# A four-layer graph network's front stage: mean and norm factor of each row read from PSUM, two transposes in one bank

## What was changed

The sum of each row (`mean`, `umean`) is written to PSUM bank 5 instead of SBUF. The factor that ScalarE leaves in SBUF is copied by VectorE to columns of the same bank (`factor`, `ufactor`), and the scaling instruction reads it there, behind a semaphore on the copy. So four two-input instructions of a group (`cent`, `hh`, `ucent` twice) have one input in PSUM and one in SBUF. Bank 5 held the transposed targets: these now go to bank 4, behind ScalarE's copy of the transposed sources out of it, and TensorE makes them two counts into the next group instead of right behind the sources. `lnv`, `rstd` and all ScalarE instructions keep their places and sizes, apart from the bank that the copy of targets reads.

```diff
--- before.py
+++ after.py
@@ -545,15 +545,17 @@
         tab, deg = sb("tab", [HI, 2, HALF, 2]), sb("deg", [HI, 2, HALF])
         xin = H["xin"]
         cent, square, hh = sb("cent", [P, 2 * W]), sb("square", [P, 2 * W]), sb("hh", [P, 2, 2 * W])
-        mean, var, lnv, rstd = (sb(a, [P, 16]) for a in ("mean", "var", "lnv", "rstd"))
+        var, lnv, rstd = (sb(a, [P, 16]) for a in ("var", "lnv", "rstd"))
         h1T, hdT, eT = sb("h1T", [P, W]), sb("hdT", [P, W]), sb("eT", [F, W])
         x2 = sb("x2", [P, 2, W])
         xu, ucent, usq = sb("xu", [P, 3, 2 * W]), sb("ucent", [P, 2 * W]), sb("usq", [P, 2 * W])
-        umean, uvar, ulnv, urstd = (sb(a, [P, 16]) for a in ("umean", "uvar", "ulnv", "urstd"))
+        uvar, ulnv, urstd = (sb(a, [P, 16]) for a in ("uvar", "ulnv", "urstd"))
+
+        mean, factor, umean, ufactor = (bank[5][:, 16 * i:16 * i + 16] for i in range(4))
         edge, logit = sb("edge", [P, 2, W // 2]), sb("logit", [2, 2, W])
         s = sems(nc, ctx, "fr", "zeroed hot far hot_d counted tabled logged rooted stored looked kx2:2 kxd:4 kh:2 x2 edges:2 "
-                 "mean cent squared var lnv rstd hh h1_t hd_t e_t h1T hdT e0T e1T msg logits msg_out logit_out klog:2 "
-                 "u_in:3 u_kept:3 umean ucent usq uvar ulnv urstd uh u_x2")
+                 "mean cent squared var lnv rstd factor hh h1_t hd_t e_t h1T hdT e0T e1T msg logits msg_out logit_out klog:2 "
+                 "u_in:3 u_kept:3 umean ucent usq uvar ulnv urstd ufactor uh u_x2")
 
         s.update(H["landed"])
 
@@ -711,7 +713,7 @@
 
                 def turns(g):
 
-                    k, w = g % 2, w_of(g)
+                    k = g % 2
                     pe.wait_ge(s["edges"][k], 16 * (2 * (g // 2 + 1) + (1 if k == 0 else 0)))
                     if g > 0:
                         pe.wait_ge(s["logit_out"], g)
@@ -720,14 +722,16 @@
                     last.then_inc(s["e_t"], 1)
                     pe.wait_ge(s["hh"], g + 1)
                     if g > 0:
-                        pe.wait_ge(s["h1T"], g)
+                        pe.wait_ge(s["hdT"], g)
                     for j in range(pairs_of(g)):
                         last = pe.transpose(bank[4][:, j * P:j * P + P], hh[:, k, j * P:j * P + P], C["ident"][:, :])
                     last.then_inc(s["h1_t"], 1)
-                    if g > 0:
-                        pe.wait_ge(s["hdT"], g)
+
+                def turn_targets(g):
+                    k, w = g % 2, w_of(g)
+                    pe.wait_ge(s["h1T"], g + 1)
                     for j in range(pairs_of(g)):
-                        last = pe.transpose(bank[5][:, j * P:j * P + P], hh[:, k, w + j * P:w + j * P + P],
+                        last = pe.transpose(bank[4][:, j * P:j * P + P], hh[:, k, w + j * P:w + j * P + P],
                                             C["ident"][:, :])
                     last.then_inc(s["hd_t"], 1)
 
@@ -751,7 +755,11 @@
                 for t in range(LEAD):
                     count(t)
                 for t in range(n + 1):
-                    for c in counts(t)[0]:
+                    for c in counts(t)[0][:2]:
+                        count(c)
+                    if t > 0:
+                        turn_targets(t - 1)
+                    for c in counts(t)[0][2:]:
                         count(c)
                     if t > 0:
                         products(t - 1)
@@ -788,7 +796,7 @@
                     act.wait_ge(s["h1_t"], g + 1)
                     act.activation(h1T[:, 0:w], bank[4][:, 0:w], ACT.Copy).then_inc(s["h1T"], 1)
                     act.wait_ge(s["hd_t"], g + 1)
-                    act.activation(hdT[:, 0:w], bank[5][:, 0:w], ACT.Copy).then_inc(s["hdT"], 1)
+                    act.activation(hdT[:, 0:w], bank[4][:, 0:w], ACT.Copy).then_inc(s["hdT"], 1)
 
                 def deviations(g):
                     t, w = 2 * tiles(g), 2 * w_of(g)
@@ -885,7 +893,9 @@
                         v.wait_ge(s["h1_t"], g - 1)
                         v.wait_ge(s["hd_t"], g - 1)
                         v.wait_ge(s["kh"][k], g // 2 * 16)
-                    v.scalar_tensor_tensor(rows3(hh[:, k, :], g), rows3(cent, g), 0.0, wide(rstd, g), ALU.max, ALU.mult) \
+                    v.tensor_copy(factor[:, 0:2 * tiles(g)], rstd[:, 0:2 * tiles(g)]).then_inc(s["factor"], 1)
+                    v.wait_ge(s["factor"], g + 1)
+                    v.scalar_tensor_tensor(rows3(hh[:, k, :], g), rows3(cent, g), 0.0, wide(factor, g), ALU.max, ALU.mult) \
                         .then_inc(s["hh"], 1)
                     v.wait_ge(s["hh"], g + 1)
                     if g >= 2:
@@ -908,7 +918,9 @@
                 def unit_normalise(g):
                     v.wait_ge(s["urstd"], g + 1)
                     c = unit_rows(ucent[:, :])
-                    v.scalar_tensor_tensor(c, c, 0.0, unit_wide(urstd), ALU.max, ALU.mult).then_inc(s["uh"], 1)
+                    v.tensor_copy(ufactor[:, :], urstd[:, :]).then_inc(s["ufactor"], 1)
+                    v.wait_ge(s["ufactor"], g + 1)
+                    v.scalar_tensor_tensor(c, c, 0.0, unit_wide(ufactor), ALU.max, ALU.mult).then_inc(s["uh"], 1)
                     v.wait_ge(s["uh"], g + 1)
                     v.tensor_tensor(xu[:, g % 3, :], xu[:, g % 3, :], ucent[:, :], ALU.add).then_inc(s["u_x2"], 1)
```

## The computation

```python
def _layernorm(x, axis=-1, eps=1e-05):
    m = jnp.mean(x, axis=axis, keepdims=True)
    v = jnp.var(x, axis=axis, keepdims=True)
    return (x - m) / jnp.sqrt(v + eps)

def _L0_gnn_ref(n_feat, e_feat, src, dst, W_msg_w, W_msg_b, W_w, W_b, a):
    feat_cat = jnp.concatenate([n_feat[src], n_feat[dst], e_feat], axis=1)
    w_feat = feat_cat @ W_w.T + W_b
    logits = jax.nn.leaky_relu(w_feat @ a[:, 0])
    # softmax of the logits over the edges of each dst -> att
    msg = feat_cat @ W_msg_w.T + W_msg_b
    agg = jax.ops.segment_sum(att[:, None] * msg, dst, num_segments=N_NODES)
    return jax.nn.relu(agg)
...
h = jnp.maximum(_layernorm(x, axis=-1), 0.0)
x = x + _L0_gnn_ref(h, edge_attr_32, src, dst, ...)
# then three graph convolutions, each behind the same norm and with a residual
```

## The kernel as it stood

| what | value |
|---|---|
| time, median of 3 runs | 2607.51 us (2604.5 to 2612.16) |
| the profiled execution | 2613.69 us, span 2611.9 us |
| busy share of the span: GpSimd / VectorE / TensorE / ScalarE | 74% / 72% / 69% / 50% |
| 350 to 400 us (front stage): GpSimd / VectorE / TensorE / ScalarE busy | 40.25 / 37.02 / 36.86 / 26.71 us |
| 650 to 700 us (behind the front stage): the same | 35.45 / 37.29 / 26.74 / 17.21 us |

### Its profile

The page is one execution under the profiler, slowest core; times in us unless marked ns, Lnnn a source line. Parts: engine busy times, 40 slices in busy tenths (PEclk is TensorE's granted clock), DMA queues, the critical chain, the costliest instruction groups (busy, mean ns, idle before and its releaser), DMA issues.

```text
span 2611.9 us, 26017 instructions
## 1 busy us (share of the span) xinstructions
PE 1813.6 (69%) x6414; PEld 870.0 (33%) x6414; DVE 1872.8 (72%) x3014; ACT 1300.1 (50%) x2694; POOL 1926.4 (74%) x1775
## 2 busy tenths in 40 slices
PE   3877667774699387887888888777888888860000
PEld 1333233332354143433444334333444334430000
DVE  6987777653788557896999878886999789960000
ACT  2765555542488355553666556554666566620000
POOL 5788888775777777773777677775777677777776
PEclk9998888887799689997999889998999899985555
DMA  2333332222577445343434446663444344440000
GB/s 64 105 112 92 110 92 86 73 66 75 169 241 241 136 131 169 121 140 109 117 116 122 123 127 189 191 188 120 127 123 127 109 142 135 134 140 22 23 22 20
DMA packets 240170, 309.75 MB, mean 119 GB/s; under 512 B 86875, under 2 KB 102389, under 8 KB 239896
## 3 DMA queue, kind: packets, MB, share of 16 engines
q1 hardware_dynamic: 183576, 281.76, 33.5%
q0 software_dynamic: 56448, 26.34, 5.6%
HBM read 188.24 MB, written 144.91 MB: 128 GB/s over the span
## 4 chain that ended last, share of the span: by engine, by line
DVE 20%; POOL 19%; PE 16%; issue 12%; ACT 6%; DMA 1%; DVEq 0%; SPq 0%; ACTq 0%; POOLq 0%
POOL mn_ring L515 11%; POOL out_dram L1871 7%; PE bank L1173 5%; DVE mn_total L1555 4%; DVE node_h L1379 4%; PE bank L1177 2%; PE bank L1182 2%; PE bank L1916 2%; PE bank L1167 2%; DVE node_h L1424 2%; PE bank L1187 1%; ACT node_square L1300 1%; DVE mn_scaled L1571 1%; DVE node_x L1403 1%; ACT node_std L1284 1%
## 5 line engine op out<-in xcount | busy, mean ns | idle before, releaser
L515 POOL DMA_INDIRECT mn_ring<-slot_rows,addr_i x980 | 1043.4, 1065 | 394.4 <-issue 293.1
L1173 PE MATMUL bank<-node_x,center 128*128 128x512 f32 x492 | 252.9, 628 | 78.7 <-DVE node_h L1379 74.3
L515 POOL DMA_INDIRECT xin<-in_x_dram,src_i x196 | 249.7, 1274 | 71.7 <-issue 59.4
L515 POOL DMA_INDIRECT found<-node_table,look_i x196 | 212.5, 1084 | 83.1 <-issue 62.1
L515 POOL DMA_INDIRECT xin<-in_x_dram,dst_i x196 | 225.9, 1153 | 63.5 <-issue 59.4
L1182 PE MATMUL bank<-node_h,wconv 128*128 128x512 f32 x492 | 266.3, 624 | 0.3 <-DVE mn_sums L1689 0.3
L1177 PE MATMUL bank<-node_square,mean 128*128 128x512 f32 x492 | 260.9, 613 | 2.8 <-ACT node_std L1279 2.1
L1300 ACT ACTIVATE node_square<-bank 128x512 f32<-128x512 f32 x246 | 146.0, 593 | 212.2 <-PE bank L1173 212.1
L1294 ACT ACTIVATE node_act<-bank,bias 128x512 f32<-128x512 f32 x246 | 168.5, 685 | 160.0 <-PE bank L1182 159.6
L1871 POOL DMA_INDIRECT out_dram<-keep,scat_i x196 | 192.6, 983 | 62.4 <-issue 62.4
L1187 PE MATMUL bank<-node_act,wconv 128*128 128x512 f32 x442 | 228.6, 600 | 0.8 <-ACT node_act L1294 0.8
(11 more groups left out here) (332 smaller groups left out, 3832.2 us busy)
## 6 DMA issues: line engine op xcount, KB each, us to landing
mn_ring<-local SPq DMA_DIRECT2D x120, 256.0 KB, 4.3
out_dram<-node_rows SPq DMA_DIRECT2D x98, 256.0 KB, 3.2
mn_rin<-res SPq DMA_DIRECT2D x96, 256.0 KB, 3.7
local<-node_rows SPq DMA_DIRECT2D x96, 256.0 KB, 2.7
slot_rows<-keep SPq DMA_DIRECT2D x96, 256.0 KB, 2.0
mn_fcol<-f_rows SPq DMA_DIRECT2D x192, 128.0 KB
res<-mn_x SPq DMA_DIRECT2D x72, 256.0 KB, 2.8
node_x_in<-in_x_dram SPq DMA_DIRECT2D x64, 256.0 KB, 2.9
```

What stands on the lines that cost most here:

```text
L515: return eng.indirect_dma_start(out=dest, out_offset=None, in_=table, in_offset=bass.IndirectOffsetOnAxis(ap=index, axis=0), bounds_check= ...
L1173: pe.matmul(bank[i][:, :], C["center"][:, :], src, start=True, stop=True).then_inc(s["centered"][i], 1)
```

## Measured

New time over old: 0.976, so faster.

The changed kernel takes 2545.61 us (median of 4, 2542.66 to 2547.14) against 2606.01 us of the kernel before (median of 4 on the same terms). The ratio is 0.976, 95% interval 0.9746 to 0.9774: 60 us less.

The account below looks back on a forecast made before the run. The prediction took GpSimd's gathers to bound the front stage. Saving 3 us in some 14 groups with units and 1.5 in the rest, less losses, gave about 50 us: 2557 us, range 2538 to 2582.

Parts of the forecast that it names:

- What bounds the stage: Front stage: GpSimd issues gathers without a break; VectorE waits for rows 6.3 us a group; TensorE, ScalarE and VectorE have slack.
- The mechanism: Front stage: a gather beginning beside a VectorE instruction with two SBUF inputs takes 2.05 us instead of 1.00, held until it ends.
- The rival: Front stage: hold-ups come from VectorE's activity as such, not its second SBUF input, so gathers stay slow; slower outcome's chance 0.03.
- the two factor copies: VectorE, front stage: the small copies add perhaps 0.2 us a group, against 6 us idle.
- the 84 us of lateness: Front stage: busy time of 392 gathers above 1.00 us each, the most to win; roughly 70 to 75% expected freed.
- its terms for a group and for the losses: Front stage: 3 us in some 14 groups with units, 1.5 in the rest; remaining additions and first groups lose some.
- TensorE's own loop: Front stage: it looks like 21 us a group, against a group falling to 21.5, so it may clip a few us.
- The way to a slower time: Front stage: gathers stay as slow and the targets' late turn stretches each group by 1 us, 2632 us; chance of slower 0.03.

## Review

### Why the prediction came out right, and where a step of it missed

**The main cause.** GpSimd issues 392 gathers of node rows one behind the other, and VectorE instructions that were already running held many of them. With the change fewer were held: the gathers were busy for 475.6 us before and 413.3 us after, and the kernel became 60 us faster (2606.0 to 2545.6 us). Some 41 us of that come from reading four small inputs (two means, two norm factors) from PSUM instead of SBUF, and some 20 us from a gap that the copy of the factor opens ahead of the scaling of each group (`hh`).

**What bounds the stage: right.** The forecast was that GpSimd issues gathers without a break and the other engines have slack. In both traces GpSimd has 0.3 us between gathers and one other wait, of 4.0 us, in the whole stage. Over eight kernels the time less the gathers' busy time is 2131 to 2135 us (the time is a median, the busy time that of the profiled execution):

| kernel | gathers busy, us | time, us |
|---|---|---|
| before | 475.6 | 2606.6 |
| transposes moved alone | 473.1 | 2605.75 (before beside it: 2609.8) |
| factor copies alone | 456.8 | 2588.7 (before beside it: 2609.8) |
| the change, all four tiles in SBUF | 455.4 | 2586.6 |
| the change, factors in SBUF | 419.5 | 2551.6 |
| the change | 413.3 | 2545.6 |
| the change and 29 us of VectorE work with an input in PSUM | 414.2 | 2546.5 |
| the same, with that input in SBUF | 415.1 | 2550.3 |

**The mechanism: right in kind.** The forecast was that a VectorE instruction with two SBUF inputs holds a gather that begins beside it until it ends, and that one input in PSUM frees the gather. Putting the four tiles back into SBUF, with all else of the change kept, cost 41 us (2586.6 against 2545.6). The rival, that VectorE's activity as such holds GpSimd, fell by 24 instructions of the same shape and duration added to the changed kernel. With one input in PSUM none of the 22 gathers that began beside them was late, and the time stayed at 2546.5 us. With both inputs in SBUF all six gathers that began beside the first of four were late, by 0.33 to 0.43 us; the time, 2550.3 us, shows little of it, as the later gathers began where an instruction was about to end. What the forecast lacked is the phase: only a gather that begins while the instruction is already running, with more than about 0.1 us to go, is held. The Trainium skill, page "SBUF — State Buffer", section "Who interferes with whom", says that a VectorE instruction with at most one SBUF input, outside the two-port modes, doesn't contend with GpSimd, and one with two SBUF inputs contends with a GpSimd instruction that reads SBUF. By that rule the gathers would be freed, and the trace agrees: a unit's centring that began 0.04 to 0.06 us ahead of a gather made it late by 1.04 or 1.05 us in 13 of 15 cases before and in none of 9 after.

**Where the gain comes from: a third was put down to the wrong part.** The forecast priced the two factor copies as 0.2 us of added work a group and gave the whole gain to the second SBUF input. The copies, alone and all in SBUF, made the kernel 21 us faster (2588.7 against 2609.8, ratio 0.9909, interval 0.9884 to 0.9934). Before, `hh` followed a one-hot (a short VectorE instruction of the degree count) without a gap, and the gather that the one-hot held stayed held to the end of `hh`, in nearly every group: 31.6 us in all. With the copy and its wait `hh` starts about 0.12 us behind the one-hot's end, the gather goes ahead in that gap, and 6.9 us are left. Taken part by part, the 60 us are about 20 from the gap that the copy makes (2606.6 to 2586.6 us, with transposes moved, copies made and all four tiles in SBUF), 35 from the two means in PSUM (to 2551.6 us), and 6 from the two factors in PSUM (to 2545.6 us). The split holds for this order; what the factors' place is worth without the copies was not run. The moved transposes give a few us at most (ratio 0.998, 0.9966 to 0.9995).

Part of the match is luck. The forecast freed 70 to 75% of the 84 us of lateness, by the share of two-input work that loses its second SBUF input, which is 59 to 63 us, and the gathers lost 62.3 us. (Its own figures, 4.9 of 6.8 us and 2.4 of 3.1 us, give 72 and 77%.) But about 20 of them came from the gap, which the forecast had down as a cost. The place of the tiles alone gave 41 us, for which the time would have been about 2566 us, an estimate from 2606.6 less 41, and in the range as well.

**The size: its terms for a group and for the losses were wrong.** The sum, 3 us in 14 groups with units and 1.5 us in the other 11, is 58.5 us; the forecast put 50, for additions that would still hold gathers, for the first groups, and for TensorE's own loop. The measured gain is 60 us. Units are in 17 groups, not 14. From one group's centring to the next, the first five groups took 0.4 us longer each than before, the next eleven, all with units, 4.5 us less (25.3 to 20.7 us on average), and the last seven 1.8 us less. So the first groups lost their gain, as forecast, and a later group with units gave half as much again as its term. The additions, with two SBUF inputs in both kernels, hold gathers for 5.0 us in all after the change (4.0 in the units, 1.1 in `x2`, the addition behind `hh`), though their own time is 17 x 1.22 + 24 x 0.69 = 37 us. Eight of the 17 unit additions and five of the `x2` held a gather; the other unit additions had 0.1 us or less to go when a gather began. TensorE clipped nothing: no gather waited for it.

**The way to a slower time: wrong.** It had the gathers as slow as ever and each group 1 us longer by the late transposes, 2632 us. The transposes moved alone gave 2605.75 us beside 2609.8, and in the changed kernel no gather beside a centring with the mean in PSUM was late.

**What stays open.** How much the means in PSUM give with the transposes as before wasn't tried, as bank 5 is then taken. And some 14 us of late gathers after the change overlap no two-input instruction. All of them lie beside one-hots, while the 80 gathers beside neither kind were late by 0.01 us at most; that one-hots, with a single input, hold them is likely but not shown, as no run took the one-hots away. Nor did a run vary the gap alone, without a copy in it.

### What to carry to other kernels

Where GpSimd's indirect DMAs bound a stage, compare a gather's longest and shortest issue and look in the timeline at what VectorE runs in its first tenth of a microsecond: a small operand of a long two-input instruction, moved to PSUM, frees the gathers at no cost to VectorE (1.22 us either way). Before you price such a hold by the share of time that the instructions take, look at the phase: two streams with fixed periods meet at the same offsets in each group, so a tiny instruction or a gap can be worth 20 us (the copies alone), and four instructions of 1.22 us with two SBUF inputs in a row held one gather by 0.34 us. When a change has several parts, undo each alone, the harmless-looking copy too.

### What the runs showed of the hardware that was not expected

A gather can be caught only near its start. In the kernel before, centring instructions that began 0.20 to 0.05 us ahead of a gather made it late by 0.90 to 1.04 us, the later the start the longer. Those that began from 0.01 us ahead of it to 0.03 us behind it didn't touch it, although they ran beside it for its whole 1.00 us. At 0.04 us ahead both happened. Two unit centrings of the kernel before, 0.05 and 0.04 us ahead of their gathers:

```profile
193.13 1.23 DVE L901 SCALAR_TENSOR_TENSOR fr_ucent<-fr_umean,fr_xu 128x1024 f32<-128x1024 f32 x1
...
193.18 2.04 POOL L515 DMA_INDIRECT xin<-in_x_dram,src_i  x1 [0.30 <-issue]
```
```profile
446.91 1.30 DVE L901 SCALAR_TENSOR_TENSOR fr_ucent<-fr_umean,fr_xu 128x1024 f32<-128x1024 f32 x1
...
446.95 0.99 POOL L515 DMA_INDIRECT xin<-in_x_dram,src_i  x1 [0.30 <-issue]
```

The first gather is late by 1.04 us and the second by nothing. In the second it is the VectorE instruction that is longer, 1.30 us instead of 1.23: it looks as if whichever comes first goes first and the other waits, but VectorE for 0.07 us alone and not for the gather's whole 1.00 us. In all of these traces the lateness of a gather caught by a two-input instruction is, to 0.02 us, the end of that instruction less the gather's start less about 0.13 us. For the first pair that gives 194.36 - 193.18 - 0.13 = 1.05 us. And an instruction with 0.10 us or less to go when the gather starts doesn't hold it: none of the 17 unit additions of the kernel before did. The second thing is that a hold passes from one instruction to the next when they follow without a gap (one-hot to `hh`, late by 1.37 us), and ends where a short copy and its wait stand between them (0.24 us).
